# Expert bias: from a one-row matrix product to a VectorE addition on the residual row

## The diff under test

The bias rows of all experts are loaded to all 128 partitions (1 MB in place of 8 KB). The one-row product on TensorE that added the bias in PSUM goes. VectorE, right behind the normalization of a chunk, writes residual + bias * route probability to the chunk's output row, and the finishing operation adds the scaled product to that. The finishing operation waits for a new semaphore that counts these additions.

```diff
-        ebs = sbuf("ebs", [1, E, D])
+        ebs = sbuf("ebs", [P, E, D])
@@
+        f_xb = sem("f_xb")
@@ sync
-                for dst, src in ((ews[:], ew), (ebs[:], eb)):
+                for dst, src in ((ews[:], ew), (ebs[:], eb.to_broadcast([P, E, D]))):
                     sp.dma_start(dst, src).then_inc(load_e, 16)
@@ tensor
                 pe.matmul(o, xfT[cc % 4][:, 0:P], ews[:, bass.ds(e, 1), :].rearrange("p a d -> p (a d)"),
-                          start=True, stop=False)
-                pe.matmul(o, ones_r[:], ebs[0:1, bass.ds(e, 1), :].rearrange("p a d -> p (a d)"),
-                          start=False, stop=True).then_inc(f_y, 1)
+                          start=True, stop=True).then_inc(f_y, 1)
@@ vector, norm_chunk
                 dve.tensor_scalar(xfn[i % 4][:, 0:D], xin[b][:, c, 0:D], xin[b][:, c, D:D + 1],
                                   xin[b][:, c, D + 1:D + 2], ALU.subtract, ALU.mult).then_inc(f_xf, 1)
+                dve.scalar_tensor_tensor(out=yo[b][:, c, :], in0=ebs[:, e2 * 2 + b, :],
+                                         scalar=xin[b][:, c, D + 2:D + 3], in1=xin[b][:, c, 0:D],
+                                         op0=ALU.mult, op1=ALU.add).then_inc(f_xb, 1)
@@ vector, finish_chunk
                 dve.wait_ge(f_y, e2 * (2 * CHUNKS) + i + 1)
+                dve.wait_ge(f_xb, e2 * (2 * CHUNKS) + i + 1)
                 dve.scalar_tensor_tensor(out=yo[b][:, c, :], in0=fyb[i % 4][:, 0:D], scalar=xin[b][:, c, D + 2:D + 3],
-                                         in1=xin[b][:, c, 0:D], op0=ALU.mult, op1=ALU.add).then_inc(f_o, 1)
+                                         in1=yo[b][:, c, :], op0=ALU.mult, op1=ALU.add).then_inc(f_o, 1)
@@ vector, ahead of the experts' loop
+            dve.wait_ge(load_e, 16 * 2)
```

## The computation

```python
h = h + _L0_attn_ref(_layernorm(h), ...)
xf = _layernorm(h).reshape(N, D)                 # N = 16384, D = 128
probs = softmax(xf @ switch_w.T + switch_b)      # E = 16 experts
route_probs, routes = max(probs), argmax(probs)
keep = pos < capacity                            # pos: place of the row in its expert's queue
buf = zeros((E, capacity, D)).at[routes, pos].set(xf)
y = einsum('ecd,efd->ecf', buf, expert_w) + expert_b[:, None, :]
out = where(keep, y[routes, pos], xf) * route_probs
h = h + out
```

## Baseline

| | |
|---|---|
| time, median (three runs: 2824.38, 2825.09, 3114.93) | 2825.09 us |
| profiled execution, its own time | 2827.99 us |
| span of its profile | 2826.1 us |
| TensorE busy | 2671.2 us (95%) |
| VectorE busy | 1756.1 us (62%) |
| ScalarE busy | 1595.8 us (56%) |
| GpSimd busy | 431.0 us (15%) |
| mean granted TensorE clock | 0.939 |
| experts' phase, 2558 to 2822 us: TensorE, VectorE, ScalarE, GpSimd busy | 252.99, 109.14, 43.96, 157.51 us |
| granted clock in that phase | 0.50 |

### Its profile

One profiled execution on the slowest core, in us unless ns is written; L12 is line 12 of the kernel. 1 busy time (PEld: TensorE's weight loads), 2 busy tenths in 40 slices (PEclk: granted clock), 3 DMA queues, 4 the chain that ended last, 5 costly groups with the idle time before them and its releaser, 6 DMA issues.

```text
span 2826.1 us, 30406 instructions
## 1 busy us (share of the span) xinstructions
PE 2671.2 (95%) x10096; PEld 1650.1 (58%) x10096; DVE 1756.1 (62%) x4139; ACT 1595.8 (56%) x2793; POOL 431.0 (15%) x453
## 2 busy tenths in 40 slices
PE   4799999999999999999999999999999999867998
PEld 3455656665656565555665566565565656535666
DVE  4366666666766666666676676676676666543443
ACT  2465666666666666666666666666666666531111
POOL 2002001100200200200200110020020010005655
PEclk9999999999999999999999999999999999975555
DMA  9301000100100100000100000010010010002111
GB/s 178 59 0 19 8 7 12 17 7 1 22 5 5 17 6 5 17 6 5 18 6 5 13 10 5 1 21 1 5 17 5 5 13 5 5 5 78 59 47 31
DMA packets 60698, 53.27 MB, mean 19 GB/s; under 512 B 12556, under 2 KB 53325, under 8 KB 60417
## 3 DMA queue, kind: packets, MB, share of 16 engines
q1 hardware_dynamic: 47106, 34.81, 5.1%
q0 software_dynamic: 13440, 16.54, 3.7%
HBM read 24.25 MB, written 38.34 MB: 22 GB/s over the span
## 4 chain that ended last, share of the span: by engine, by line
PE 92%; DVE 3%; ACT 2%; issue 1%; SPq 1%; POOL 1%; DMA 0%; POOLq 0%; DVEq 0%
PE bank L503 29%; PE bank L588 16%; PE bank L556 9%; PE bank L624 4%; PE bank L605 4%; PE bank L550 4%; PE bank L538 4%; PE bank L542 4%; PE bank L718 4%; PE bank L633 4%; PE bank L716 2%; PE bank L710 2%; PE bank L655 1%; PE bank L656 1%; PE bank L597 1%
## 5 line engine op out<-in xcount | busy, mean ns | idle before, releaser
L588 PE MATMUL bank<-hid,w2s 128*128 128x512 f32 x1024 | 501.6, 599 | 0.0
L1418 POOL DMA_INDIRECT slot_rows<-row,slot x128 | 132.4, 1034 | 2171.8 <-DVE slot L1287 2140.9
L771 ACT ACTIVATE hid<-bank,zb 128x512 f32<-128x512 f32 x512 | 332.4, 682 | 103.7 <-PE bank L503 101.0
L556 PE MATMUL bank<-sq,mean_all 128*128 128x512 f32 x576 | 303.4, 608 | 34.0 <-ACT sq L785 33.5
L790 ACT ACTIVATE rs<-bank,eps_tower 128x512 f32<-128x512 f32 x256 | 176.0, 687 | 175.2 <-PE bank L556 173.6
L503 PE MATMUL bank<-x_hi,up_hi 128*128 128x512 f32 x512 | 255.4, 499 | 14.0 <-DVE x_hi L1097 12.8
L588 PEld LDWEIGHTS bank<-hid,w2s 128*128 128x128 f32 x1024 | 187.2, 189 | 115.6 <-issue 85.9
L503 PE MATMUL bank<-x_hi,up_lo 128*128 128x512 f32 x512 | 217.7, 425 | 0.0
L1092 DVE SCALAR_TENSOR_TENSOR x<-bank,zdown,rs 128x512 f32<-128x512 f32 x128 | 95.3, 746 | 193.0 <-ACT rs L793 193.0
L503 PE MATMUL bank<-x_lo,up_hi 128*128 128x512 f32 x512 | 214.8, 420 | 0.0
L785 ACT ACTIVATE sq<-bank,zdown 128x512 f32<-128x512 f32 x128 | 88.0, 688 | 202.7 <-PE bank L588 200.9
(11 more groups left out here) (260 smaller groups left out, 5654.7 us busy)
## 6 DMA issues: line engine op xcount, KB each, us to landing
slot_rows<-void_row SPq DMA_DIRECT2D x16, 660.0 KB, 13.5
out_rows<-plain SPq DMA_DIRECT2D x32, 256.0 KB, 2.3
w1s<-slot_rows SPq DMA_DIRECT2D x8, 660.0 KB, 3.9
xin<-slot_rows SPq DMA_DIRECT2D x8, 660.0 KB, 4.0
out_rows<-hid,idp POOLq DMA_INDIRECT x160, 2.1
rows<-in_emb,idx POOLq DMA_INDIRECT x132, 3.7
slot_rows<-row,slot POOLq DMA_INDIRECT x128, 2.3
w1s<-in_w SPq DMA_DIRECT2D x1, 1024.0 KB, 7.9
```

What stands on the lines that cost most here:

```text
L556: pe.matmul(b[:], mean_all[:], sq[s][:], start=True, stop=True).then_inc(s_var[s], 1)
L588: mm = pe.matmul(z[:], w2s[:, l, j, :], hid[s][:, j, :], start=False, stop=j == FB - 1)
L771: act.activation(hid[s][:, j, :], bank(s, f"up{j}", l)[:], ACT.Relu, bias=zb1[:, l, j:j + 1]) \
L1418: pool.indirect_dma_start(slots_dram, bass.IndirectOffsetOnAxis(ap=slot[s][:, q:q + 1], axis=0), row[s][:, q, :], None, bounds_check=E * S ...
```

## Expected

The prediction took TensorE to pace the experts' phase, then GpSimd's scatters at 1.28 to 1.30 us a chunk. Saving 51 to 54 us gave 2825 - 52 = 2773 us, range 2767 to 2790.

## Measured

| | before | after |
|---|---|---|
| median | 2825.99 us (4 runs) | 2779.12 us (4 runs, 2778.67 to 2788.09) |
| span of the profiled execution | 2826.1 us | 2777.5 us |
| its own time | 2827.99 us | 2779.29 us |
| mean granted clock of TensorE | 0.939 | 0.964 |

One of the four times of the kernel before, 3114.93 us, is a slow execution that the ratio and its interval leave out; without it the median before is 2825.09 us.

A forecast was written before the change was run, and what follows sets the result against it.

The forecast's parts named there:

- The step that TensorE paced and loses 0.72 us a chunk: Experts' phase: TensorE paces at 1.56 us a chunk; dropping the one-row bias product takes 0.72 us, leaving about 0.84.
- The step that only part of 115 us is saved, since GpSimd takes over: Experts' phase: 115 us if nothing else came up, but the pace passes to GpSimd's scatters, so 51 to 54 us.
- The ceiling: Experts' phase: saving of 115 us if nothing else came up, with TensorE left about 0.84 us a chunk.
- The step that VectorE has room for the addition: Experts' phase: the added 128x128 VectorE operation costs about 0.3 us; VectorE needs some 1.0 us a chunk with waits.
- The term of 1.28 to 1.30 us a chunk on GpSimd, and so 51 to 54 us saved: Experts' phase: scatter of 0.983 us plus 0.30 gap; 204 to 207 us for 159 intervals instead of 258.
- its operations on SBUF hold GpSimd up: Rival, experts' phase: busy VectorE slows GpSimd, 1.65 us a chunk, phase 262 us, time 2829 us; no separate chance given.
- The step that the gaps at the ends of the expert pairs vanish: Ends of the eight expert pairs: two output buffers of ten chunks keep GpSimd a backlog, so gaps there vanish.

## Review

### Why the prediction was right, and which term was mis-sized

**The outcome and its cause.** The time fell from 2825.99 to 2779.12 us, ratio 0.9844 (0.9818 to 0.9869). In the last phase, which handles 160 chunks of 128 rows, TensorE lost its one-row product of 0.72 us a chunk, and the pace passed to GpSimd's output scatters. They started 1.62 us apart before and 1.36 us apart after; the closest mean spacing that any run reached is 1.29 us. The forecast was 2773 us with a range of 2767 to 2790, so the time lies inside the range and 6 us above the forecast.

**The step that TensorE paced and loses 0.72 us a chunk.** Right. With the one-row product put back, and all the rest of the change kept, the kernel took 2824.94 us against 2824.65 for the kernel before, ratio 1.0003 (0.9993 to 1.0012). The removal of the product is the whole gain.

**The step that only part of 115 us is saved, since GpSimd takes over.** Right in its mechanism. In the changed kernel GpSimd waits for data once, 9.1 us at the start of the phase; VectorE waits 74.2 us for output buffers that the scatters have to free. With the scatters left out, and plain stores from SyncE in their place, the kernel took 2688.31 us in its one run, and the 160 chunks were computed in 128 us. So some 91 us of the changed kernel stand behind the scatters. The ceiling itself was set too low: the prediction left TensorE 0.84 us a chunk at a granted clock of 0.50, but without the scatters a chunk took 0.80 us at a clock of 0.88, and VectorE, busy for 124 of 126 us, was the limit.

**The step that VectorE has room for the addition.** Right as to VectorE. The addition takes 0.34 us, 0.26 from start to start, and with the product in place it cost nothing. VectorE needs 0.78 us for a chunk, less than the 1.0 us that was reckoned.

**The term of 1.28 to 1.30 us a chunk on GpSimd, and so 51 to 54 us saved.** This is the term that was mis-sized. The scatters started 1.36 us apart, over 215.9 us in place of 258.0, so the phase gave 42.1 us. The prediction took the price of a scatter from a trace in which VectorE was busy for 109 of 264 us beside it, and named "its operations on SBUF hold GpSimd up" only as a rival, at 2829 us. It happened, in a mild form: 40 of 160 scatters took 1.21 to 1.26 us in place of 0.98, some 10 us in all. The cause is the new addition's second SBUF input. With the bias read from PSUM, and the same operations of VectorE for each chunk in the same order, no scatter took more than 1.021 us and the starts spanned 205.0 us, inside the 204 to 207 us of the prediction's sum. In that kernel 25 scatters began as close to an addition as the long ones had, and none of them was long.

The Trainium skill has this as a rule in "SBUF — State Buffer", section "Who interferes with whom": a VectorE instruction with two SBUF inputs contends with a GpSimd instruction that reads SBUF, because its second input comes through the shared read interface, while one with at most one SBUF input, outside the 2-port modes, does not. The traces agree as far as this: every scatter of 1.21 us or more began just before a two-input addition, and the long ones went when one of its inputs was in PSUM. They do not show it for every such meeting: 13 scatters that met the addition of a buffer's first chunk took 0.98 to 1.02 us, and why is open. What the scatter reads from SBUF at that moment, no run shows.

**Why the total came out nearer than the term.** That was luck. The profiled spans differ by 48.6 us: 42.1 in the last phase and 6.5 ahead of it. The 6.5 are no effect of the change that could be shown. The first output scatter began between 2556.3 and 2564.4 us in the profiles of five kernels whose work ahead of this phase is the same but for the size of the bias load. The two ends of that range both have the large load. The shift is old by then: the first store of output rows, far ahead of the last phase, began at 243.3 us in the changed kernel, at 250.5 in the kernel before and at 252.1 in the one with the bias in PSUM. The kernel with the large load and the product put back, whose first scatter began at 2556.6 in its profile, had the median of the kernel before. Of the 46.9 us between the medians, 42.1 are explained; the rest stays open.

**The step that the gaps at the ends of the expert pairs vanish.** Right. The experts run in eight pairs, and before the change some scatters at the pairs' ends stood over 3 us apart. In the changed kernel GpSimd had work over all these ends, with the fixed 0.30 us gap only.

### What to carry to other kernels

When an engine is relieved, price the next one by its own back-to-back pace (here 0.98 us and a 0.30 us gap per indirect DMA of 128 rows), not by how long it was seen to sit idle. Then ask what the moved work does to that next engine: packed operations of VectorE with two SBUF inputs made one scatter in four 0.26 us longer, and with one input in PSUM they did not. Once the scatters pace the phase, work taken from TensorE should bring nothing more, and a change to VectorE brings only what it takes off the scatters themselves, here 10.9 us of the phase.

### What the runs showed of the hardware that was not expected

A long scatter locks in: 1.25 us and the 0.30 gap are two periods of VectorE's 0.78 us, so it meets the same operation again. Most of these series, of two to four scatters, ended when VectorE ran out of buffers and stopped.

The scatter had started first, by 0.01 to 0.06 us, and grew all the same, the more the later the addition ended: to 1.21 us where the addition started 0.01 us behind it, to 1.25 at 0.05 us.

The hold-up goes both ways. In the changed kernel a normalization that starts 0.53 us into a scatter took 0.51 us in place of 0.34, and the scatter stayed at 0.98. That scatter is also one of the 13 that were spared although an addition began with them (timeline of the kernel after):

```profile
2639.55 0.35 DVE L1342 SCALAR_TENSOR_TENSOR hid<-ebs,xin 128x128 f32<-128x128 f32 x1
2639.55 0.98 POOL L1447 DMA_INDIRECT out_rows<-hid,idp  x1 [0.30 <-issue]
...
2640.08 0.51 DVE L1340 TENSOR_SCALAR hid<-xin 128x128 f32<-128x128 f32 x1
```

With the normalization written as an operation with two SBUF inputs, one that also started 0.53 us into a scatter of 0.98 us took 0.34 us. So it is the form with one tensor input that is held up there. It cost no time here, since VectorE has slack.

TensorE's clock rose with the change. The stretch from 2600 to 2640 us, before and after (us; busy us of PE, PEld, DVE, ACT, POOL with counts; granted clock, DMA share, GB/s):

```profile
2600.00:2640.00 40.00, 38.95 (x126) 27.30 (x124) 17.04 (x53) 6.87 (x25) 24.41 (x25) 0.50 0.18 55
...
2600.00:2640.00 40.00, 19.58 (x89) 15.01 (x89) 22.68 (x89) 8.08 (x30) 30.86 (x31) 0.76 0.20 63
```

Before, the clock was granted at 0.50 (the 1.2 GHz level) while TensorE was busy for 38.95 of 40 us; after, at 0.76 on average while it was busy for 19.58 of 40 us. The transposes fell from 472 to 398 ns on average, some single ones from 0.47 to 0.33 us. With plain stores in place of the scatters the phase had 0.88. In the changed kernel this is worth nothing, as TensorE waits for VectorE, and VectorE for GpSimd's buffers, anyway.
